# Pool's long subtractions issued in two or three pieces, in a cross-attention and mixture-of-experts kernel

## The chip, the cores and the metric

The kernel runs on one core of a Trainium2 chip. The metric is device time in microseconds (us), the median of several executions of the whole program. The core has five engines that work side by side and meet at semaphores: TensorE (PE in the profile; PEld is its weight load), VectorE (DVE), ScalarE (ACT), GpSimd (POOL, called Pool here) and SyncE (SP), which here only issues DMAs.

## The reference

Shapes: x is 32 batches of 56 rows of 128; the context is 32 batches of 1500 rows of 128; 16 heads of 64. All data are float32.

```
x = x + attention(layernorm(x), context)          # no norm on the context
  q, k, v = xn Wq^T, context Wk^T, context Wv^T   # per head
  out     = softmax(q k^T / 8) v                  # 56 x 1500 scores per batch and head
  result  = out Wo^T + bo
x = x + ffn(layernorm(x))
  shared  = silu(x gate^T) * (x up^T) down^T      # hidden 352
  probs   = softmax(x gate_w^T); the two best of 8 experts, their weights scaled to sum 1
  routed  = sum over the two experts of weight * ffn_expert(x)
```

## The kernel before, in words

**Products in two parts.** TensorE multiplies in a rounded float32 format (F32R). To keep precision, each operand is held as a high part (the value rounded) and a low part (the value less its high part), and each product is three matmuls: high by high, high by low, low by high. For the context (in two layouts, ctxT and ctx) and for A (the queries of one batch already multiplied by the key weights, 896 columns), Pool makes both parts: `round_hi` (line 411) and `rest_lo` (line 414, the subtraction). For the softmax weights ScalarE makes the high part (pT_hi, line 964) and VectorE the low part (pT_lo, line 1107).

**Steps.** A batch has 896 rows of scores (16 heads by 56 queries) in 7 tiles of 128. One step is one tile; two batches make a pair of 14 steps (n = 0 to 13), and there are 16 pairs. The order of each engine is written out by hand: every engine has a function `step(k, n)` for pair k and step n, and `turns` calls it, unrolled for the first two pairs and the last, in a loop for the thirteen between. In a step
- TensorE makes the scores S of tile n (lines 644 to 646, three thirds of 500 columns), multiplies some earlier weights with the context (`values`, lines 665 to 667, into Ups) and transposes the weights of tile n-1 (line 682, in three parts, each needing the normalised third and a free bank, that is the pT_lo of the tile before);
- VectorE takes the maxima of S (line 1130), sums and reciprocals (1117, 1119), and pT_lo; between these it runs the small instructions of the router, which are spread over the steps (`beside`);
- ScalarE takes the exponentials (line 950) and pT_hi, and copies half of the finished Ups to U (`copy_U`, lines 972 and 973) in steps 5 and 12;
- Pool normalises the weights of tile n in three instructions (line 574), each with the reciprocal that VectorE made.

**Pool's other work** stands ahead of the normalisation in fixed steps, u being the batch of the pair and i the step of the batch: i = 0 rounding of the next batch's ctxT, i = 1 its subtraction (`split_T_lo`), i = 2 rounding and subtraction of A (`split_A`), i = 3 rounding of ctx, i = 4 its subtraction. In pair steps: ctxT subtraction in 1 and 8, A in 2 and 9, ctx in 4 and 11. The router's Newton steps (lines 472 and 474) stand in steps 10 and 12, its scatter (two indirect DMAs, line 495) in step 12. Each context comes through one raw buffer: after a subtraction Pool waits for its end and releases the buffer (`raw_free`), and SP then starts the next load. TensorE waits for the subtractions at the first tile of a batch (`ctxT_split`, `A_split`) and ahead of the first context chunk (`ctx_split`, steps 5 and 12).

**Around the loop.** At the start, for batch 0, Pool makes the ctxT parts and four subtractions of 224 columns for A, while VectorE normalises x in 15 tiles (line 1079). In step 1 of the first pair VectorE also casts two 112x112 tables (tri_r and ones_r, lines 1144 and 1145). After the last pair come the shared expert, the last rows of the router (the normalised row, line 1261, waits for the scatter before it), the routed experts, gathered by DMA, and the sum.

Of the kernel before, what the change touches and what calls it, by code (L numbers as in the profile page):

```python
# [18 lines left out]
B, NQ, D, M = 32, 56, 128, 1500  # L19
SCALE = DH ** -0.5  # L20
EPS = 1e-5
ROWS = HEADS * NQ
TILES = ROWS // P
KP, KC = 125, 12
QUADS, CQ = 3, 4
THIRD = M // 3
# [45 lines left out]
def build_kernel(nc, x_tok, ctx, ctxT, wq, wk, wv, woT, bo, gate_wT, guT, dT, out):  # L72
    with ExitStack() as st:
        def sb(stack, name, shape, dt=F32):
            return stack.enter_context(nc.sbuf_tensor(name, shape, dt))
# [4 lines left out]
        def sem(name):  # L80
            return st.enter_context(nc.semaphore(name))
# [27 lines left out]
        ctxT_hi, ctxT_lo, ctx_hi, ctx_lo, A_hi, A_lo = ([None, None] for _ in range(6))  # L109

        with ExitStack() as early:
# [5 lines left out]
            raw = sb(early, "raw", [P, KC * D])  # L118
# [80 lines left out]
        ctxT_split, ctx_split, A_split = sem("ctxT_split"), sem("ctx_split"), sem("A_split")  # L199
# [50 lines left out]
        def first(k):  # L250
            return isinstance(k, int) and k == 0
# [16 lines left out]
        def after_two(k):  # L268
            return not (isinstance(k, int) and k < 2)
# [133 lines left out]
        def _(pool):  # L403
            def held(sem, value):

                if not isinstance(value, int) or value > 0:
                    pool.wait_ge(sem, value)
                    pool.sem_inc(pool_held, 1)

            def round_hi(out, in_):  # L410
                nc.gpsimd.tensor_scalar(out, in_, 1.0, 1.0, ALU.mult, ALU.mult).then_inc(pool_hi, 1)

            def rest_lo(out, in_, hi):
                return nc.gpsimd.tensor_tensor(out, in_, hi.bitcast(F32), ALU.subtract)  # L414

            def split_T_hi(b, u, loads):
                pool.wait_ge(raw_loaded, 16 * loads)
                held(s_ready, 3 * TILES * (b - 1))
                round_hi(ctxT_hi[u][:], raw[:, 0:M])  # L420

            def split_T_lo(u, his):
                pool.wait_ge(pool_hi, his)
                rest_lo(ctxT_lo[u][:], raw[:, 0:M], ctxT_hi[u][:]).then_inc(ctxT_split, 1)

            def split_A(k, u, his):
                pool.wait_ge(A_copied, AEV * k + AEV)
                held(s_ready, 3 * TILES * (2 * k + u - 1))
                src = A_raw[:, u, :, :].rearrange("p h q -> p (h q)")
                round_hi(A_hi[u][:], src)  # L430
                pool.wait_ge(pool_hi, his)
                rest_lo(A_lo[u][:], src, A_hi[u][:]).then_inc(A_split, 1)

            nc.gpsimd.memset(eps[:], EPS).then_inc(eps_ready, 1)
            nc.gpsimd.memset(ident[:], 0.0).then_inc(ident_zero, 1)
# [20 lines left out]
            for j in range(AEV):  # L456
                pool.wait_ge(A_copied, j + 1)
                heads = slice(j * HPE, j * HPE + HPE)
                rows = slice(j * HPE * NQ, (j + 1) * HPE * NQ)
# [3 lines left out]
            def residual(q):  # L463
                pool.wait_ge(res_loaded, 16 * q + 16)
                pool.wait_ge(loaded_rows, 32)
                nc.gpsimd.tensor_tensor(x_res[:], x_res[:], bo_rows[:], ALU.add).then_inc(res_ready, 1)
# [10 lines left out]
            def second_row(q):  # L477

                if isinstance(q, int) and q == 0:
                    pool.wait_ge(tables_ready, 6)  # L480
                held(x2_ready, q + 1)
                nc.gpsimd.tensor_copy(xw[:, 1, 0:D], xw[:, 0, 0:D]).then_inc(ids_copied, 1)
                nc.gpsimd.tensor_copy(xw[:, :, IDCOL:IDCOL + 1].bitcast(I32), ids[:, :, bass.ds(q, 1)]).then_inc(ids_copied, 1)
# [5 lines left out]
            def scatter(q):  # L489
                pool.wait_ge(xs_cleared, 32 * (TQ + 1))  # L490
                pool.wait_ge(ids_copied, 2 * q + 2)
                pool.wait_ge(weights_ready, q + 1)
                held(slots_ready, q + 1)
                for c in range(2):
                    pool.indirect_dma_start(out=xs_dram, out_offset=bass.IndirectOffsetOnAxis(ap=slot_at[:, c:c + 1], axis=0),
                                            in_=xw[:, c, :], in_offset=None).then_inc(xs_sent, 16)
# [30 lines left out]
            def step(k, n):  # L527
                u, i = n // TILES, n % TILES
                b, nu = 2 * k + u, 1 - u
                if n == 12 and after_two(k):  # L530
                    scatter(k - 2)
                if n == 5 and not first(k):
                    residual(k - 1)
                if n == 0 and after_two(k):
                    second_row(k - 2)
                if n == 1 and after_two(k):
                    keep(k - 2)
                if no_next(k) and n == STEPS - 2:
                    pool.wait_ge(A_made, AEV * PAIRS)
                    pool.wait_ge(x2T_kept, PAIRS - 2)  # L540
                    for c in range(4):
                        x2_round(c)
                last_batch = no_next(k) and u == 1
                his = 3 * b + 1 if not last_batch else 3 * b - 1
                loads = 2 * b + 1 if not last_batch else 2 * b
                if not last_batch:
                    if i == 0:
                        split_T_hi(b + 1, nu, loads + 1)
                    if i == 1:
                        split_T_lo(nu, his + 1)  # L550
                        pool.wait_ge(ctxT_split, b + 2)
                        pool.sem_inc(raw_free, 1)
                    if i == 2:
                        split_A(k + u, nu, his + 2)
                if i == 3:
                    pool.wait_ge(raw_loaded, 16 * (loads + 2))
                    held(pv_done, 2 * b - 2)
                    round_hi(ctx_hi[u][:], raw[0:KP, :].rearrange("p (c d) -> p c d", c=KC))
                if i == 4:
                    pool.wait_ge(pool_hi, his + 3)  # L560
                    rest_lo(ctx_lo[u][:], raw[0:KP, :].rearrange("p (c d) -> p c d", c=KC), ctx_hi[u][:]).then_inc(ctx_split, 1)
                    pool.wait_ge(ctx_split, b + 1)
                    pool.sem_inc(raw_free, 1)
                if n == 10 and not first(k):
                    newton(k - 1, 0)
                    newton(k - 1, 1)
                if n == 12 and not first(k):
                    newton(k - 1, 2)
                g = k * STEPS + n
                held(rec_done, g + 1)  # L570
                pr = probs[n % 2]
                for t in range(3):
                    c = slice(t * THIRD, t * THIRD + THIRD)
                    nc.gpsimd.tensor_scalar(pr[:, c], pr[:, c], rec_sum[:, n % 2:n % 2 + 1], 1.0, ALU.mult, ALU.mult).then_inc(norm_done, 1)  # L574
# [49 lines left out]
            for r in range(SL):  # L624
# [3 lines left out]
                    in_=y_sb[r % YB][:], in_offset=None).then_inc(y_sent[r % YB], 16)  # L628
# [893 lines left out]
```

## Time and profile before

| what | value |
|---|---|
| three runs | 1528.51, 1530.19 (median), 1532.14 us |
| profiled execution | 1528.5 us, its span 1526.8 us |
| granted TensorE clock, mean | 0.991 of full speed |
| busy 0 to 60 us: PE, DVE, ACT, POOL | 49.83, 40.83, 31.78, 34.05 us |
| busy 200 to 1290 us (1090 us) | 1086.82, 826.46, 698.18, 747.99 us |
| busy 1380 to 1440 us | 45.67, 41.27, 28.25, 34.61 us |

The span is the time from the first instruction to the last in one profiled execution. Busy times are per engine and overlap each other. In a timeline, a row gives the start and the length of an instruction or of several alike (x3), and in brackets how long the engine had been idle before it and what ended that wait; rows of neighbouring instructions may overlap by some tens of nanoseconds, since an engine takes up the next one while the one ahead still writes. "issue" means that the profile shows nothing that was waited for.

### The profile page before, as it was taken

What the parts mean: (1) busy time and instruction counts of PE and PEld (TensorE: products, weight loads), DVE (VectorE), ACT (ScalarE), POOL (GpSimd) and SP (SyncE); (2) the same over time, 40 slices, a digit from 0 to 9 for tenths busy, and PEclk for the clock granted to TensorE, in tenths of its full rate; (3) what the DMA queues carried; (4) which work ended last, traced back from release to release, by engine and by line L of the source; (5) the groups of instructions that cost most, each with busy time, mean ns of one, the idle gap of its engine ahead of it and who ended that gap; (6) DMA issues with size and microseconds to landing.
All of it is one profiled execution on the core that took longest, in us unless ns stands there. A gap on an engine that the chain in (4) does not pass through costs nothing.

```text
span 1526.8 us, 31353 instructions
## 1 busy us (share of the span) xinstructions
PE 1482.2 (97%) x8994; PEld 1334.6 (87%) x8994; DVE 1142.6 (75%) x2774; ACT 956.5 (63%) x2413; POOL 1000.5 (66%) x1149
## 2 busy tenths in 40 slices
PE   7999999999999999999999999999999999997896
PEld 6889898898989899999989898989989898987796
DVE  6776777777786877777787868777787868776776
ACT  4766665656565666656566666656565666655474
POOL 4676766757576667767575767676675757669243
PEclk9999999999999999999999999999999999998998
DMA  8555111101100111101111011111011101131123
GB/s 162 86 97 97 57 42 45 39 27 43 43 29 35 46 40 46 40 25 42 43 43 36 31 40 46 40 46 40 23 43 43 40 30 40 41 110 58 30 65 106
DMA packets 62289, 77.78 MB, mean 51 GB/s; under 512 B 19424, under 2 KB 50384, under 8 KB 62240
## 3 DMA queue, kind: packets, MB, share of 16 engines
q1 hardware_dynamic: 60096, 73.01, 17.2%
q0 software_dynamic: 2144, 4.16, 0.8%
q8 instruction: 25, 0.41, 0.1%
q14 instruction: 24, 0.20, 0.0%
HBM read 63.24 MB, written 13.91 MB: 51 GB/s over the span
## 4 chain that ended last, share of the span: by engine, by line
PE 91%; DVE 3%; POOL 2%; DMA 2%; issue 1%; ACT 1%; SPq 0%; POOLq 0%; DVEq 0%; ACTq 0%
PE turned L682 19%; PE Ups L665 10%; PE S L644 10%; PE Ups L667 10%; PE Ups L666 10%; PE S L646 9%; PE S L645 9%; PE misc L697 3%; PE misc L709 3%; PE Ups L841 1%; PE turned L822 1%; DMA x_by_rank<-xw,slot_at 1%; PE S L812 1%; PE S L814 1%; PE S L813 1%
## 5 line engine op out<-in xcount | busy, mean ns | idle before, releaser
L950 ACT ACTIVATE probs<-S,small 128x500 f32<-128x500 f32 x672 | 450.1, 673 | 444.6 <-DVE small L1134 444.6
L574 POOL TENSOR_SCALAR probs<-probs,small 128x500 f32<-128x500 f32 x672 | 447.7, 683 | 384.1 <-DVE small L1119 366.7
L1107 DVE TENSOR_TENSOR pT_lo<-turned,pT_hi 125x512 fp32r<-125x512 f32 x672 | 450.5, 684 | 198.7 <-ACT pT_hi L964 197.9
L1130 DVE TENSOR_REDUCE small<-S 128x1 f32<-128x500 f32 x672 | 450.0, 676 | 105.3 <-PE S L646 103.1
L964 ACT ACTIVATE pT_hi<-turned 125x512 fp32r<-125x512 f32 x672 | 377.0, 602 | 43.3 <-PE turned L682 39.7
L682 PEld LDWEIGHTS turned<-ident,probs 128*125 128x125 f32 x2688 | 329.1, 188 | 20.9 <-POOL probs L574 8.1
L682 PE MATMUL turned<-ident,probs 128*125 128x128 f32 x2688 | 334.1, 273 | 7.8 <-DVE pT_lo L1107 4.6
L665 PE MATMUL Ups<-pT_hi,ctx_hi 125*128 125x512 f32 (+1 forms) x768 | 284.1, 370 | 1.7 <-issue 0.9
L667 PE MATMUL Ups<-pT_hi,ctx_lo 125*128 125x512 f32 (+1 forms) x768 | 281.4, 366 | 0.0
L644 PE MATMUL S<-ctxT_hi,A_hi 128*128 128x500 f32 x672 | 279.3, 416 | 2.0 <-POOL A_lo L414 1.7
L666 PE MATMUL Ups<-pT_lo,ctx_hi 125*128 125x512 f32 (+1 forms) x768 | 279.2, 364 | 0.0
L646 PE MATMUL S<-ctxT_hi,A_lo 128*128 128x500 f32 x672 | 260.6, 388 | 0.0
L645 PE MATMUL S<-ctxT_lo,A_hi 128*128 128x500 f32 x672 | 260.1, 387 | 0.0
L665 PEld LDWEIGHTS Ups<-pT_hi,ctx_hi 125*128 125x128 f32 x768 | 144.6, 188 | 27.0 <-issue 8.8
L666 PEld LDWEIGHTS Ups<-pT_lo,ctx_hi 125*128 125x128 f32 x768 | 145.4, 189 | 19.1
L667 PEld LDWEIGHTS Ups<-pT_hi,ctx_lo 125*128 125x128 f32 x768 | 144.4, 188 | 17.4
L646 PEld LDWEIGHTS S<-ctxT_hi,A_lo 128*128 128x128 f32 x672 | 126.0, 187 | 25.5
L644 PEld LDWEIGHTS S<-ctxT_hi,A_hi 128*128 128x128 f32 x672 | 126.6, 188 | 22.2 <-issue 3.3
L645 PEld LDWEIGHTS S<-ctxT_lo,A_hi 128*128 128x128 f32 x672 | 126.9, 189 | 17.0
L950 ACT ACTIVATION_READ_ACCUMULATOR probs<-S,small 128x1 f32 x672 | 133.3, 198 | 0.0
L414 POOL TENSOR_TENSOR ctx_lo<-raw,ctx_hi 125x1536 fp32r<-125x1536 f32 x32 | 111.7, 3489 | 0.0
L414 POOL TENSOR_TENSOR ctxT_lo<-raw,ctxT_hi 128x1500 fp32r<-128x1500 f32 x32 | 109.4, 3418 | 0.1
(189 smaller groups left out, 1519.0 us busy)
## 6 DMA issues: line engine op xcount, KB each, us to landing
raw<-ctxT SPq DMA_DIRECT2D x32, 750.0 KB
raw<-ctx SPq DMA_DIRECT2D x32, 750.0 KB
x_by_rank<-template SPq DMA_DIRECT2D x14, 516.0 KB, 9.8
gu_raw<-guT SPq DMA_DIRECT2D x9, 352.0 KB, 5.1
xs<-x_by_rank SPq DMA_DIRECT2D x35, 65.0 KB, 1.9
d_raw<-dT SPq DMA_DIRECT2D x9, 192.0 KB, 5.1
y_back<-y_by_choice SPq DMA_DIRECT2D x6, 256.0 KB, 3.9
x_res<-x_tok SPq DMA_DIRECT2D x16, 56.0 KB, 7.0
```

What stands on the lines that cost most here:

```text
L574: nc.gpsimd.tensor_scalar(pr[:, c], pr[:, c], rec_sum[:, n % 2:n % 2 + 1], 1.0, ALU.mult, ALU.mult).then_inc(norm_done, 1)
L644: nc.tensor.matmul(out, A_hi[u][:, r], ctxT_hi[u][:, c], start=True, stop=False)
L645: nc.tensor.matmul(out, A_hi[u][:, r], ctxT_lo[u][:, c], start=False, stop=False)
L646: nc.tensor.matmul(out, A_lo[u][:, r], ctxT_hi[u][:, c], start=False, stop=True).then_inc(s_ready, 1)
L665: nc.tensor.matmul(out, ctx_hi[u][:, c, :], pT_hi[half][:, c, :], start=(c == 0), stop=False)
L666: nc.tensor.matmul(out, ctx_hi[u][:, c, :], pT_lo[half][:, c, :], start=False, stop=False)
L667: mm = nc.tensor.matmul(out, ctx_lo[u][:, c, :], pT_hi[half][:, c, :], start=False, stop=(c == KC - 1))
L682: mm = nc.tensor.transpose(turned[q][0:KP, j, :], probs[(n - 1) % 2][:, c:c + KP], ident[:])
L950: nc.scalar.activation(probs[n % 2][:, t * THIRD:t * THIRD + THIRD], S[:, t, 0:THIRD], ACT.Exp, bias=neg_max[:, n % 2:n % 2 + 1], accum_ou ...
L964: nc.scalar.activation(pT_hi[half][:, q * CQ:q * CQ + CQ, place * P:place * P + P], turned[q][0:KP, :, :], ACT.Copy).then_inc(hi_done, 1)
L1107: nc.vector.tensor_tensor(pT_lo[half][:, c, r], turned[q][0:KP, :, :], pT_hi[half][:, c, r].bitcast(F32), ALU.subtract).then_inc(lo_done, 1)
L1130: nc.vector.tensor_reduce(part_max[:, t:t + 1], S[:, t, 0:THIRD], AX.X, ALU.max).then_inc(pmax_done, 1)
```

## The change

A new helper `rest_parts` calls `rest_lo` once for each of several column ranges and returns the last instruction, which alone raises the semaphore. The ctxT subtraction becomes three instructions of 500 columns, the ctx subtraction three of 4 chunks (512 columns), the A subtraction two of 448 columns. The four subtractions for A of batch 0 at the start stay as they are, and so do all roundings. Waits, semaphores, their counts and the order of everything else are the same.

```diff
@@ -413,6 +413,12 @@
             def rest_lo(out, in_, hi):
                 return nc.gpsimd.tensor_tensor(out, in_, hi.bitcast(F32), ALU.subtract)
 
+            def rest_parts(out, in_, hi, parts):
+
+                for p in parts:
+                    ins = rest_lo(out(p), in_(p), hi(p))
+                return ins
+
 
             def split_T_hi(b, u, loads):
                 pool.wait_ge(raw_loaded, 16 * loads)
@@ -421,7 +427,8 @@
 
             def split_T_lo(u, his):
                 pool.wait_ge(pool_hi, his)
-                rest_lo(ctxT_lo[u][:], raw[:, 0:M], ctxT_hi[u][:]).then_inc(ctxT_split, 1)
+                thirds = [slice(t * THIRD, t * THIRD + THIRD) for t in range(3)]
+                rest_parts(lambda c: ctxT_lo[u][:, c], lambda c: raw[:, c], lambda c: ctxT_hi[u][:, c], thirds).then_inc(ctxT_split, 1)
 
             def split_A(k, u, his):
                 pool.wait_ge(A_copied, AEV * k + AEV)
@@ -429,7 +436,8 @@
                 src = A_raw[:, u, :, :].rearrange("p h q -> p (h q)")
                 round_hi(A_hi[u][:], src)
                 pool.wait_ge(pool_hi, his)
-                rest_lo(A_lo[u][:], src, A_hi[u][:]).then_inc(A_split, 1)
+                halves = [slice(0, ROWS // 2), slice(ROWS // 2, ROWS)]
+                rest_parts(lambda c: A_lo[u][:, c], lambda c: src[:, c], lambda c: A_hi[u][:, c], halves).then_inc(A_split, 1)
 
             nc.gpsimd.memset(eps[:], EPS).then_inc(eps_ready, 1)
             nc.gpsimd.memset(ident[:], 0.0).then_inc(ident_zero, 1)
@@ -558,7 +566,9 @@
                     round_hi(ctx_hi[u][:], raw[0:KP, :].rearrange("p (c d) -> p c d", c=KC))
                 if i == 4:
                     pool.wait_ge(pool_hi, his + 3)
-                    rest_lo(ctx_lo[u][:], raw[0:KP, :].rearrange("p (c d) -> p c d", c=KC), ctx_hi[u][:]).then_inc(ctx_split, 1)
+                    rows = raw[0:KP, :].rearrange("p (c d) -> p c d", c=KC)
+                    quads = [slice(c * CQ, c * CQ + CQ) for c in range(QUADS)]
+                    rest_parts(lambda c: ctx_lo[u][:, c, :], lambda c: rows[:, c, :], lambda c: ctx_hi[u][:, c, :], quads).then_inc(ctx_split, 1)
                     pool.wait_ge(ctx_split, b + 1)
                     pool.sem_inc(raw_free, 1)
                 if n == 10 and not first(k):
```

## Rows read from the trace of the kernel before

**Rows 1.** The page's first part: busy us (share of the span) and instructions.

```profile
PE 1482.2 (97%) x8994; PEld 1334.6 (87%) x8994; DVE 1142.6 (75%) x2774; ACT 956.5 (63%) x2413; POOL 1000.5 (66%) x1149
```

**Rows 2.** Waits of TensorE, 200 to 1290 us: in total, times, longest.

```profile
PE turned L682 <- POOL probs L574: 1.6, 1, 1.6
PE turned L682 <- DVE pT_lo L1107: 0.8, 1, 0.8
```

**Rows 3.** Pool's instructions grouped by line and shape: busy us, mean ns, idle before.

```profile
L414 POOL TENSOR_TENSOR ctx_lo<-raw,ctx_hi 125x1536 fp32r<-125x1536 f32 x32 | 111.7, 3489 | 0.0
...
L414 POOL TENSOR_TENSOR ctxT_lo<-raw,ctxT_hi 128x1500 fp32r<-128x1500 f32 x32 | 109.4, 3418 | 0.1
...
L414 POOL TENSOR_TENSOR A_lo<-A_raw,A_hi 128x896 fp32r<-128x896 f32 x31 | 65.2, 2104 | 2.6
...
L472 POOL TENSOR_SCALAR r_term<-r_rstd,r_half 112x1 f32<-112x1 f32 x45 | 15.1, 337 | 3.7 <-POOL r_rstd L474 3.1
...
L414 POOL TENSOR_TENSOR A_lo<-A_raw,A_hi 128x224 fp32r<-128x224 f32 x4 | 2.5, 663 | 0.2 <-POOL ctxT_lo L414 0.2
```

**Rows 4.** Timeline of Pool, start: start us, length us, work, idle before and releaser.

```profile
20.00 2.53 POOL L414 TENSOR_TENSOR A_lo<-A_raw,A_hi 128x224 fp32r<-128x224 f32 x4 [0.18 <-POOL ctxT_lo L414]
```

**Rows 5.** Timeline of Pool, steps 3 and 9 to 13 of one pair.

```profile
718.87 2.00 POOL L574 TENSOR_SCALAR probs<-probs,small 128x500 f32<-128x500 f32 x3 [1.06 <-DVE small L1119]
...
756.08 2.09 POOL L414 TENSOR_TENSOR A_lo<-A_raw,A_hi 128x896 fp32r<-128x896 f32 x1
...
758.54 2.00 POOL L574 TENSOR_SCALAR probs<-probs,small 128x500 f32<-128x500 f32 x3 [0.36 <-DVE small L1119]
...
766.34 3.51 POOL L414 TENSOR_TENSOR ctx_lo<-raw,ctx_hi 125x1536 fp32r<-125x1536 f32 x1
...
770.21 2.00 POOL L574 TENSOR_SCALAR probs<-probs,small 128x500 f32<-128x500 f32 x3 [0.36 <-POOL ctx_lo L414]
...
775.87 2.00 POOL L574 TENSOR_SCALAR probs<-probs,small 128x500 f32<-128x500 f32 x3 [0.37 <-POOL r_rstd L474]
...
781.25 2.00 POOL L574 TENSOR_SCALAR probs<-probs,small 128x500 f32<-128x500 f32 x3 [3.39 <-DVE small L1119]
```

**Rows 6.** Timeline of TensorE in the same pair.

```profile
770.91 0.49 PE L665 MATMUL Ups<-pT_hi,ctx_hi 125*128 125x512 f32 x1
...
778.52 1.55 PE L682 MATMUL turned<-ident,probs 128*125 128x128 f32 x12
```

**Rows 7.** Timeline of ScalarE in the same pair.

```profile
770.17 0.48 ACT L973 ACTIVATE U<-Ups 128x336 f32<-128x336 f32 x1
```

**Rows 8.** Timeline of Pool, start of the kernel.

```profile
31.55 3.41 POOL L414 TENSOR_TENSOR ctxT_lo<-raw,ctxT_hi 128x1500 fp32r<-128x1500 f32 x1
...
44.33 1.47 POOL L411 TENSOR_SCALAR ctx_hi<-raw 125x1536 fp32r<-125x1536 f32 x1 [1.17 <-DMA raw<-ctx]
```

**Rows 9.** Timeline of VectorE, start of the kernel.

```profile
31.57 3.46 DVE L1145 CAST ones_r<-ones 112x112 fp32r<-112x112 f32 x1
...
35.81 1.83 DVE L1130 TENSOR_REDUCE small<-S 128x1 f32<-128x500 f32 x3
...
37.75 1.28 DVE L1107 TENSOR_TENSOR pT_lo<-turned,pT_hi 125x512 fp32r<-125x512 f32 x2
```

**Rows 10.** Timeline of VectorE, after the last pair.

```profile
1383.23 1.28 DVE L1304 SCALAR_TENSOR_TENSOR r_best<-r_rest,tops,prefer 112x8 f32<-112x8 f32 x1
...
1396.71 5.89 DVE L1261 TENSOR_SCALAR xw<-x_row,r_mv,r_rstd 112x128 f32<-112x128 f32 x1 [0.71 <-DMA x_by_rank<-xw,slot_at]
```

**Rows 11.** Timeline of ScalarE, start of the kernel.

```profile
33.71 0.21 ACT L950 ACTIVATION_READ_ACCUMULATOR probs<-S,small 128x1 f32 x1
```

**Rows 12.** Timeline of TensorE, start of the kernel and last pair.

```profile
38.57 1.27 PE L682 MATMUL turned<-ident,probs 128*125 128x128 f32 x8 [1.04 <-DVE pT_lo L1107]
...
49.41 1.27 PE L682 MATMUL turned<-ident,probs 128*125 128x128 f32 x8 [1.21 <-DVE pT_lo L1107]
...
1367.48 0.70 PE L682 MATMUL turned<-ident,probs 128*125 128x128 f32 x4 [1.37 <-POOL probs L574]
```

## The prediction, made before the changed kernel was run

> **What bounds the kernel now.** I read the page first. TensorE is busy for 1482.2 of 1526.8 us and Pool for 1000.5 [rows 1], so Pool has a third of the span free, and a dearer Pool instruction costs time only where TensorE stands waiting for it. The second view was the waits of TensorE between 200 and 1290 us, some thirteen pairs of batches: two waits in all, 1.6 and 0.8 us, both in step 12 of the third pair, where Pool issues its first scatter [rows 2]. So the steady loop is bound by TensorE, one pair takes 84.5 us, and Pool's subtractions lie beside it. What is left to look at is where Pool comes close in a pair, and the start and end of the kernel, where TensorE does wait. For these I read the timelines of Pool, TensorE, VectorE and ScalarE over one pair, and over the first 60 and the last 180 us.
>
> **What the split adds.** Before, 32 subtractions of 128x1500, 32 of 125x1536 and 31 of 128x896 take 3418, 3489 and 2104 ns [rows 3]. From 896 to 1500 columns the time grows by 1314 ns, 2.18 ns a column, which leaves 2104 - 896 x 2.18 = 155 ns that do not depend on the width. Back to back, one instruction starts some 40 ns before the one ahead ends (the four of 224 columns: 4 x 663 = 2652 ns of work in 2530 ns [rows 3, 4]), so a further piece adds 155 - 40 = 115 ns. The same four give a second value without a fit: 896 columns in four pieces take 2.53 us where one piece takes 2.10, that is 0.43 / 3 = 143 ns for each cut [rows 3, 4]. I take 0.13 us: +0.26 us for a context of either kind, which gets two cuts, and +0.13 us for an A, which gets one. The lower bound is 0.115 us; the four pieces cost more than the one, so a saving is excluded. The upper bound is a whole one-column instruction, 337 ns [rows 3], thus 0.67 and 0.34 us. Over the run Pool gets 64 x 0.26 + 31 x 0.13 = 20.7 us more work. Nothing of it sends a DMA; the two releases of the raw buffer in each batch come up to 0.26 us later.
>
> **The pairs in the middle: nothing.** In each pair I follow the later ends to the next instruction that waits for something else.
> Step 9: the A subtraction ends at 756.08 + 2.09 = 758.17; the normalisation behind it starts at 758.54, released by VectorE's reciprocal [rows 5]. 0.13 us fits into these 0.37, even 0.34 does.
> Step 11: the context subtraction runs from 766.34 to 769.85, and the normalisation starts 0.36 us behind it, released by it [rows 5]; this one moves by 0.26. TensorE needs the context half at 770.91. It starts then because ScalarE's copy of U ends at 770.17 + 0.48 = 770.65 and a semaphore lies between [rows 6, 7]. The subtraction's end can move from 769.85 to 770.65 before it is the later of the two: 0.80 us of room for 0.26, and for the bound of 0.67.
> Step 12: the scatter, a Newton step and the normalisation at 775.87 follow on Pool without a break and move by 0.26 too. TensorE turns that tile from 778.52 [rows 5, 6]; the first third is done at 775.87 + 0.67 = 776.54, so there are almost 2 us of room. At 781.25 Pool waits for VectorE again and the shift is gone.
> Steps 0 to 3: the later release of the raw buffer moves the rows' load and the rounding of step 3 by 0.26 us, and the normalisation after it, at 718.87, had waited 1.06 us for VectorE [rows 5], of which 0.36 is the least seen behind a Pool instruction; 0.7 us of cover.
> If these covers went, each would cost its excess once a pair, in some 14 pairs. VectorE's router instructions that can be held up by Pool (below) meet normalisations in these steps, not subtractions, so the shorter pieces free none of them.
>
> **The start: about 1.3 us won.** In step 1, VectorE casts a 112x112 table (ones_r). It starts at 31.57, 0.02 us after Pool's context subtraction, and ends at 35.03, 0.07 us after it (31.55 + 3.41) [rows 8, 9]. So the cast waits for the Pool instruction. The Trainium skill has this in "SBUF — State Buffer", section "Who interferes with whom": VectorE in a two-port mode and GpSimd lock the shared ports for a whole instruction, and the other one blocks until it ends. By that rule the cast gets in behind the first piece; a late VectorE instruction at 1383.23 agrees (1.28 us, to the end of the Pool instruction at 1384.49), the one at 1396.71 does not: it stood 5.89 us through six Pool instructions [rows 10].
> In rows: the first piece ends near 31.55 + 1.24 = 32.8 and so does the cast, 2.2 us earlier. Not all of it reaches the path. VectorE next needs ScalarE's exponentials of step 1, whose last sum ends at 33.92 [rows 11]; a row sum and a reciprocal take some 0.5 us, so the maxima of the next tile start at about 34.5 instead of 35.81: 1.3 us. The subtractions at 37.75 follow them, and the first of these releases TensorE at 38.57 after 1.04 us of waiting [rows 9, 12]. In step 4 TensorE again waits 1.21 us for VectorE, at 49.41 [rows 12], so the chain is VectorE's all the way and the gain is carried. Pool's rounding at 44.33 waits for a DMA [rows 8] and does not come earlier, but TensorE needs that tile's normalisation only at 47.6 less 1.3 = 46.3, and has it by about 46.8, within VectorE's own lag. From step 5 TensorE runs without waits and keeps the lead. Bounds: 0 (a later wait takes it back) to 2.2 us (the whole cast); I take 1.3, the row of the maxima.
> Before that, Pool's first context and A subtractions come 0.26 us later. Their cover is VectorE, which normalises 15 tiles of x until 24.9 while TensorE's first scores end at about 24.8: taken as nothing, at most 0.3.
>
> **Two places where Pool is late already: about 0.5 us lost.** In step 12 of the third pair (1.6 us) and of the last pair (1.37 us at 1367.48) TensorE waits for the normalisation that stands behind context subtraction, scatter and Newton step [rows 2, 12]. Each wait grows by 0.26 us; bounds 0.23 and 0.67 each.
>
> **The sum.** The profiled execution took 1528.5 us, 1.7 more than its span. -1.3 + 2 x 0.26 = -0.8 us, so 1527.7 us for it. It is the lowest of the three runs shown, 1.7 us under their median of 1530.19; carried to the median the forecast is 1529.4 us.
>
> **Rivals.**
> *VectorE does not get in between pieces.* For it speaks the wait of 5.89 us through six back-to-back instructions [rows 10]; against it the one at 1383.23, and others like it. Then the cast ends 0.26 us later instead of 2.2 earlier: +0.26 + 0.52 = +0.8 us, 1531.0 us.
> *Pool becomes the bound in step 11.* If a cut costs over 0.40 us, two of them use up the 0.80 us between the subtraction's end and the U copy's, and TensorE waits for the context half in every pair. At 0.6 us a cut that is 1.2 - 0.8 = 0.4 us in 14 pairs, 5.6 us, with 2 x 1.2 at the two late places and no more than 1.3 won: 1536.9 us. Against it: no row shows a piece that costs more than 0.34.
> *The wait near the end falls otherwise.* At 1396.71 VectorE's normalised row stands 5.89 us, and TensorE with it [rows 10]. If the request meets Pool's queue at another moment it may go in after one instruction, at about 1397.1, and 5.5 us are won: 1523.9 us. Against it: what releases VectorE there is the landing of Pool's own scatter, so both move together.
> *The change does nothing at all.* The cast's gain is taken back by a later wait: +0.5 us, 1530.7 us.
>
> **Chances.** Forecast 0.62, no gain at the start 0.13, VectorE shut out 0.12, the end falling otherwise 0.07, Pool the bound 0.06. Two tenths of a percent, 3.06 us, is about what a measurement of this kernel can tell from no change; the three runs shown spread over 3.6 us. The first three cases lie within it and hold 0.87; some 0.08 of them may be measured outside, 0.05 on the faster and 0.03 on the slower side. So faster 0.12, the same 0.79, slower 0.09. The range of the likeliest case with its bounds is -1.7 to +1.3 us; with the spread of the median it becomes 1526.2 to 1532.0 us.
>
> **What would show it.** Right: the three pieces of a context at 1.2 to 1.3 us each and 3.6 to 3.8 together; the ones_r cast near 1.3 us; the pair still 84.5 us; TensorE's two waits in step 12 longer by 0.2 to 0.3 us; TensorE's transposes that started at 49.41 about 1.3 us earlier. Wrong: a wait of TensorE for Pool in every pair, a changed length of the VectorE instruction at 1396.71, or a pair that is longer by over 0.05 us.

## The result: 0.45% faster, outside the range

The changed kernel takes 1522.16 us (median of 6 runs, 1520.36 to 1526.0) against 1529.16 us of before beside it. The ratio is 0.9955, with a 95% interval of 0.9939 to 0.9971: faster by about seven us, and the interval leaves out 1. The forecast was 1529.4 us, its range 1526.2 to 1532.0 us, and "the same" had 0.79. It was wrong. The profiled execution took 1521.93 us, its span 1519.9 us; the mean granted clock of TensorE is 0.991 as before, though the stretches where it is low differ at the start and the end (below). The spans differ by 6.9 us.

Line numbers of the changed kernel are 8 to 10 higher behind the edits. The busy line answers to [rows 1]: Pool has 22.3 us more (20.7 forecast) and 159 more instructions.

```profile
PE 1478.6 (97%) x8994; PEld 1333.6 (88%) x8994; DVE 1137.2 (75%) x2774; ACT 957.8 (63%) x2413; POOL 1022.8 (67%) x1308
```

Pool's groups by shape answer to [rows 3]: busy us and mean ns behind the bar.

```profile
L414 POOL TENSOR_TENSOR ctx_lo<-raw,ctx_hi 125x512 fp32r<-125x512 f32 x96 | 120.6, 1286 | 0.0
L414 POOL TENSOR_TENSOR ctxT_lo<-raw,ctxT_hi 128x500 fp32r<-128x500 f32 x96 | 118.5, 1263 | 0.1
L414 POOL TENSOR_TENSOR A_lo<-A_raw,A_hi 128x448 fp32r<-128x448 f32 x62 | 69.9, 1148 | 2.6
```

TensorE's waits between 200 and 1290 us, two in [rows 2], are none in the changed kernel. To see where the time went I laid the start of TensorE's first score matmul of every step beside that of before and took the changes from step to step:

| stretch | changed less before |
|---|---|
| start to the first step of the second pair | +0.82 us |
| third pair, step 13 (the step behind the first scatter) | -3.24 us |
| twelve pairs from the fourth on: eleven of -0.255 on average, nearly all of it in step 13, and one of -0.07 | -2.86 us |
| last pair up to its last scores | +0.04 us |
| from there to the end | -1.6 us |

All other steps from the second pair on agree within 0.06 us. One place that the forecast priced at +0.26 us (the third pair) and one that it held to be empty (the pairs) carry 6.1 of the 6.9 us.

**The first place: Pool stood for 3.7 us ahead of its first scatter.** The two timelines of Pool at the first scatter, before and then changed (start, length, work, and in brackets how long Pool was idle and what ended it):

```profile
260.31 2.00 POOL L574 TENSOR_SCALAR probs<-probs,small 128x500 f32<-128x500 f32 x3 [0.36 <-POOL ctx_lo L414]
265.99 1.19 POOL L495 DMA_INDIRECT x_by_rank<-xw,slot_at  x1 [3.68 <-issue]
...
269.66 2.00 POOL L574 TENSOR_SCALAR probs<-probs,small 128x500 f32<-128x500 f32 x3 [0.37 <-POOL r_rstd L474]
```

```profile
261.39 2.00 POOL L584 TENSOR_SCALAR probs<-probs,small 128x500 f32<-128x500 f32 x3 [0.36 <-POOL ctx_lo L414]
263.56 1.19 POOL L503 DMA_INDIRECT x_by_rank<-xw,slot_at  x1 [0.18 <-issue]
...
267.23 2.00 POOL L584 TENSOR_SCALAR probs<-probs,small 128x500 f32<-128x500 f32 x3 [0.37 <-POOL r_rstd L482]
```

Before, the scatter waits 3.68 us for nothing that the profile shows ("issue"); changed, 0.18 us. The later scatters wait 0.16 us in both. So the wait of 1.6 us of TensorE for Pool in [rows 2] was not Pool's work being late, but this one stall of 3.5 us. The 0.8 us behind it, for VectorE's pT_lo, need the stall and VectorE's row (the second place) together: in e9 below the stall stays, the row stands behind the first pT_lo, and this wait is gone. In the DMA view of 262.5 to 266 us of the kernel before, one transfer of an instruction queue lies in the stall:

```profile
q14 instruction: 1, 0.01, 0.6%
```

In the changed kernel there is none between 261.5 and 265 us; two lie between 245 and 252 us.
**The second place: a VectorE instruction that had lost a race by 0.02 us.** VectorE in step 13 of one pair, before and then changed. The row of the router (xw, line 1261, now 1271) stands between the second and the third of the maxima.

```profile
775.32 1.32 DVE L1130 TENSOR_REDUCE small<-S 128x1 f32<-128x500 f32 x2
776.55 0.73 DVE L1261 TENSOR_SCALAR xw<-x_row,r_mv,r_rstd 112x128 f32<-112x128 f32 x1
777.20 0.67 DVE L1130 TENSOR_REDUCE small<-S 128x1 f32<-128x500 f32 x1
```

```profile
771.61 1.32 DVE L1140 TENSOR_REDUCE small<-S 128x1 f32<-128x500 f32 x2
772.85 0.34 DVE L1271 TENSOR_SCALAR xw<-x_row,r_mv,r_rstd 112x128 f32<-112x128 f32 x1
773.10 0.67 DVE L1140 TENSOR_REDUCE small<-S 128x1 f32<-128x500 f32 x1
```

Pool in the same pair of the changed kernel, beside [rows 5]:

```profile
762.63 3.78 POOL L414 TENSOR_TENSOR ctx_lo<-raw,ctx_hi 125x512 fp32r<-125x512 f32 x3
766.77 1.99 POOL L584 TENSOR_SCALAR probs<-probs,small 128x500 f32<-128x500 f32 x3 [0.36 <-POOL ctx_lo L414]
...
772.42 2.01 POOL L584 TENSOR_SCALAR probs<-probs,small 128x500 f32<-128x500 f32 x3 [0.37 <-POOL r_rstd L482]
```

The normalisation has three parts of 0.67 to 0.68 us. Before, the one at 775.87 [rows 5] begins its second part at 775.87 + 0.66 = 776.53; the row asks at 776.55, stands through that part, to 777.21, and ends at 777.28. Changed, the normalisation comes later in the step by what the two cuts cost: the row asks at 772.85, inside the first part (772.42 to 773.10), and is through at 773.19 in its bare 0.34 us. The third of the maxima, the negated maximum and pT_lo follow some 0.4 us sooner. The last parts of TensorE's transposes wait for pT_lo. TensorE before and changed:

```profile
695.62 0.49 PE L644 MATMUL S<-ctxT_hi,A_hi 128*128 128x500 f32 x1
...
778.52 1.55 PE L682 MATMUL turned<-ident,probs 128*125 128x128 f32 x12
779.91 0.26 PE L715 MATMUL misc<-ident,xw 112*128 112x112 f32 x1
780.10 0.49 PE L644 MATMUL S<-ctxT_hi,A_hi 128*128 128x500 f32 x1
```

```profile
691.95 0.48 PE L654 MATMUL S<-ctxT_hi,A_hi 128*128 128x500 f32 x1
...
774.81 1.47 PE L692 MATMUL turned<-ident,probs 128*125 128x128 f32 x12
776.12 0.26 PE L725 MATMUL misc<-ident,xw 112*128 112x112 f32 x1
776.15 0.48 PE L654 MATMUL S<-ctxT_hi,A_hi 128*128 128x500 f32 x1
```

From the transposes to the next score matmul it is 1.58 us before and 1.34 changed. None of this 0.24 us is in the list of waits: 0.08 us lie inside a row of twelve instructions (1.55 against 1.47), and 0.16 us between lines 715 and 644, for which the profile names no releaser. From 695.62 to 780.10 it is 84.48 us, changed 84.20; over nine pairs the means are 84.469 and 84.214 us.

**The start and the end.** VectorE's two casts in step 1 answer to [rows 9]:

```profile
33.31 1.32 DVE L1154 CAST tri_r<-tri 112x112 fp32r<-112x112 f32 x1
34.55 1.30 DVE L1155 CAST ones_r<-ones 112x112 fp32r<-112x112 f32 x1
```

Both now wait for one piece each, 1.32 and 1.30 us, where [rows 9] has 3.46 for the second (and the first took 0.42). Step 2 is 1.63 us shorter, but the first scores come 1.33 us later and step 0 takes 1.12 us more. TensorE's transposes of 49.41 in [rows 12], forecast 1.3 us earlier, start at 50.23. Near the end nothing changed in kind; the row that answers to the last of [rows 10]:

```profile
1390.18 5.89 DVE L1271 TENSOR_SCALAR xw<-x_row,r_mv,r_rstd 112x128 f32<-112x128 f32 x1 [0.70 <-DMA x_by_rank<-xw,slot_at]
```

### The profile page after: what moved, and what is told of

Its sections match the earlier page's. It is cut to its first block, busy times and chain, and to the rows that moved or that the text cites. A ratio compares the mean times of both kernels' runs of the same rounds, so it can differ in the third digit from the quotient of the medians.

```text
span 1519.9 us, 31512 instructions
## 1 busy us (share of the span) xinstructions
PE 1478.6 (97%) x8994; PEld 1333.6 (88%) x8994; DVE 1137.2 (75%) x2774; ACT 957.8 (63%) x2413; POOL 1022.8 (67%) x1308
## 4 chain that ended last, share of the span: by engine, by line
PE 92%; DVE 2%; POOL 2%; DMA 2%; ACT 1%; issue 1%; SPq 1%; POOLq 0%; DVEq 0%; ACTq 0%
PE turned L692 19%; PE Ups L675 10%; PE S L654 10%; PE Ups L677 10%; PE Ups L676 10%; PE S L656 10%; PE S L655 10%; PE misc L707 3%; PE misc L719 3%; PE Ups L851 1%; PE turned L832 1%; PE S L822 1%; PE S L823 1%; PE S L824 1%; DMA raw<-ctxT 1%
## 5 line engine op out<-in xcount | busy, mean ns | idle before, releaser
L414 POOL TENSOR_TENSOR ctx_lo<-raw,ctx_hi 125x512 fp32r<-125x512 f32 x96 | 120.6, 1286 | 0.0
L414 POOL TENSOR_TENSOR ctxT_lo<-raw,ctxT_hi 128x500 fp32r<-128x500 f32 x96 | 118.5, 1263 | 0.1
```

## The experiments

The theory after the first reading: two mechanisms, neither of them the subtractions' shape, but where the change puts other things. (1) A block edge in Pool's program stood at the first scatter. (2) The normalisation of step 12 moves by some 0.3 us, and VectorE's row falls on a better moment. The rival: shorter Pool instructions let other engines in, so the gain comes with the pieces.

### One part of the change at a time

e1 splits the contexts in the ctx layout only:

```
# e1_ctx_only: of the change only this
+ rest_parts(lambda c: ctx_lo[u][:, c, :], lambda c: rows[:, c, :], lambda c: ctx_hi[u][:, c, :], quads).then_inc(ctx_split, 1)
```

> Only the ctx subtractions (steps 4 and 11) are split in three; ctxT and A stay whole. Theory 1 (the shift: the split makes Pool's normalisation of step 12 some 0.3 us later, so that VectorE's normalised row, line 1261, which starts at the border between its first and second third, waits for the first alone): the row takes about 0.34 us instead of 0.73 and a pair 84.21 instead of 84.47 us; -2.8 us over the loop. Theory 2 (the short pieces let VectorE in): the pair gains too, but the ctxT and A pieces have their share, so less than 0.25 us. Both: the cast of ones_r at the start takes 3.4 us as before. Theory 3 (the 3.7 us ahead of the first scatter are a late load of Pool's instructions, and 32 more instructions ahead of it moved that load): here 18 more stand ahead of the scatter, so the wait may stay or go, and nothing else explains a change of it. Total -2 to -7 us.

Measured 0.9953 (0.9939 to 0.9967). The row takes 0.35 to 0.39 us, the pair 84.207 us, the first scatter waits 0.17 us. The cast tri_r stands 3.51 us, since the ctxT subtraction is whole.

e2 splits ctxT and A only:

```
# e2_ctxT_A_only: of the change only these
+ rest_parts(lambda c: ctxT_lo[u][:, c], lambda c: raw[:, c], lambda c: ctxT_hi[u][:, c], thirds).then_inc(ctxT_split, 1)
+ rest_parts(lambda c: A_lo[u][:, c], lambda c: src[:, c], lambda c: A_hi[u][:, c], halves).then_inc(A_split, 1)
```

> Only the ctxT and A subtractions are split; ctx stays whole, so nothing ahead of step 12's normalisation moves. Theory 1: the pair stays at 84.47 us and line 1261 at 0.73 us. Theory 2: the pair gains up to 0.25 us. Both: the casts at the start wait for one piece (1.3 us) and the third tile's scores come 1.6 us earlier. Total by theory 1: -1.6 us and whatever the first scatter's wait does (14 more instructions ahead of it); by theory 2: -3 to -4.5 us.

Measured 0.9971 (0.9961 to 0.9982). VectorE in step 13 of a pair of e2:

```profile
773.99 0.73 DVE L1269 TENSOR_SCALAR xw<-x_row,r_mv,r_rstd 112x128 f32<-112x128 f32 x1
```

The row keeps its 0.73 us and the pair its length (84.463 us), the first scatter waits 0.17 us, and step 2 is 1.96 us shorter. So the gain of the pairs hangs on the ctx split alone, which in step 11 stands ahead of that normalisation; the 3.2 to 3.3 us at the first scatter come with either part, as both put instructions ahead of it. Counted from the edits these are 12 in e1 and 20 in e2, not the 18 and 14 of the expectations.

### The two mechanisms without any split

e3 leaves all subtractions whole and puts one idle memset into step 12, behind the scatter, from the third pair on (the line that makes the unused table `scratch` is left out, here and below):

```
# e3_delay, against before
+ if n == 12 and after_two(k):
+     nc.gpsimd.memset(scratch[:, 0:260], 0.0)
```

> No subtraction is split. From the third pair on Pool writes an unused table of 128x260 (about 0.27 us) in step 12, between the scatter and the Newton step. Theory 1: as good as the split in the loop: line 1261 takes 0.34 us, a pair 84.21 us, -2.8 us in all. Theory 2: no gain, a pair 84.47 us or more. Theory 3: no instruction more ahead of the first scatter, so its wait of 3.7 us stays. Casts at the start as before.

Measured 0.9970 (0.996 to 0.998). Pool and VectorE in the same pair of e3:

```profile
775.99 0.33 POOL L569 MEMSET scratch<- 128x260 f32 x1
...
777.47 2.01 POOL L577 TENSOR_SCALAR probs<-probs,small 128x500 f32<-128x500 f32 x3 [0.37 <-POOL r_rstd L475]
```

```profile
777.92 0.34 DVE L1264 TENSOR_SCALAR xw<-x_row,r_mv,r_rstd 112x128 f32<-112x128 f32 x1
```

More work on Pool, and the pair is shorter: 84.183 us, the row 0.34. The scatter still waits 3.60 us. In the profile eleven pairs gain 0.29 us each and the third 0.3, some 3.5 us; the first step of the fourth pair takes 1.40 us back. There the granted clock is 0.57 from 274 to 278 us (1.00 in the kernel before), right behind TensorE's waits of 1.84 us for the stalled Pool and 0.29 us for VectorE. The ratio says 4.6 us; the profile is 3.2 us shorter, with 1.8 us lost at the start and 2.8 us won behind the last scores, of which more below.

e4 has 32 tiny memsets at Pool's start, as many instructions as the split puts ahead of the first scatter, and nothing else:

```
# e4_filler, against before
+ for f in range(32):
+     nc.gpsimd.memset(scratch[:, 8 * f:8 * f + 8], 0.0)
```

> No subtraction is split. Pool writes 32 unused 128x8 tables at the start, while it waits for the first context (it is idle from 3.0 to 14.9 us), which puts 32 instructions more ahead of the first scatter, as many as the split does. Theory 3: the first scatter's wait falls from 3.7 to about 0.2 us and TensorE's two waits there (1.6 and 0.8 us) go: -3.2 us, and nothing else changes (pair 84.47 us, cast 3.4 us). If that wait hangs on the split in another way: no change at all.

Measured 0.9970 (0.9958 to 0.9981). Pool at the first scatter of e4:

```profile
265.69 1.19 POOL L498 DMA_INDIRECT x_by_rank<-xw,slot_at  x1 [0.17 <-issue]
```

The stall is gone, step 13 of the third pair is 3.30 us shorter, and row and pair stay (0.73 to 0.76 and 84.483 us). No instruction of the steady part was touched. The scatter there is as much the first one as before, so its being the first is not the cause.

e5 joins the two edits:

```
# e5_filler_delay, against before
+ for f in range(32):
+     nc.gpsimd.memset(scratch[:, 8 * f:8 * f + 8], 0.0)
...
+ if n == 12 and after_two(k):
+     nc.gpsimd.memset(scratch[:, 0:260], 0.0)
```

> No subtraction is split; the 32 fillers at the start and the unused table of 128x260 in step 12 together. Theory 1 and 3 add up: no wait ahead of the first scatter (-3.2 us) and pairs of 84.2 us (-2.8 us): -6.0 us, a ratio near 0.996, nearly all that the split brought, without any split. If the split's pieces themselves matter, it stays well behind the changed kernel.

Measured 0.9969 (0.9957 to 0.998): not better than each alone, by the medians. The profile does show both, -3.22 us in the third pair and 84.176 us a pair, and 4.8 us won up to the last scores. By the ratios alone the sum would be unproved: each has an interval of some 3.5 us, and start and end vary by as much as is in question.

e6 asks whether it is an edge that comes again. It is the changed kernel with 96 memsets of one column, so that 32 + 96 = 128 instructions more than before stand ahead of the scatter:

```
# e6_after_96, against the changed kernel
+ for f in range(96):
+     nc.gpsimd.memset(scratch[:, f:f + 1], 0.0)
```

> The changed kernel with 96 one-column fillers at the start, so that 128 instructions more than before stand ahead of the first scatter. 
Measured 0.9985 (0.9976 to 0.9995). Pool at the first scatter of e6:

```profile
263.12 2.01 POOL L587 TENSOR_SCALAR probs<-probs,small 128x500 f32<-128x500 f32 x3 [0.36 <-POOL ctx_lo L415]
268.72 1.19 POOL L506 DMA_INDIRECT x_by_rank<-xw,slot_at  x1 [3.60 <-issue]
```

The stall is back at 3.60 us, with a transfer of the same instruction queue beside it, while the pair keeps 84.208 us. With 0 instructions more (before, e3, e7, e9) it stalls, with 12 (e1), 20 (e2) and 32 not, with 128 again. In all five kernels that stall, a transfer of 8 KB on q14 starts 2.0 us before the scatter; in the eight others the last one starts 7 us or more before it. That fits blocks of 128 instructions, or of 64. The Trainium skill, in "Advanced Engine Details and Errata", section "ISA Cache", has engines keep their instructions in two cache lines of 16 KB, 256 instructions each, whose size can be set. Loading in such blocks agrees with these runs.
e7 delays the normalisation by another length, with a sum of two rows (112x128) in the memset's place:

```
# e7_delay_460, against before
+ if n == 12 and after_two(k):
+     nc.gpsimd.tensor_tensor(scratch[0:PT, 0:D], bo_rows[:], bo_rows[:], ALU.add)
```

> No subtraction is split; in step 12 Pool adds two constant tables of 112x128 (about 0.42 us) instead of writing a table (0.27). Theory 1 by its mechanism: the first third of the normalisation ends later than line 1261 begins, at about 776.97 on the clock of before, and the row waits until there: 0.5 us, between the 0.73 and the 0.34 seen so far, and a pair gains less than 0.25 us, about 0.15. If any later start of the normalisation gives the full gain, 0.34 and 84.2 us. The first scatter's wait stays at 3.6 us.

Measured 0.9976 (0.9966 to 0.9987). Pool and VectorE in the same pair of e7:

```profile
777.07 2.01 POOL L577 TENSOR_SCALAR probs<-probs,small 128x500 f32<-128x500 f32 x3 [0.37 <-POOL r_rstd L475]
```

```profile
777.41 0.42 DVE L1264 TENSOR_SCALAR xw<-x_row,r_mv,r_rstd 112x128 f32<-112x128 f32 x1
```

The row asks 0.34 us into the first part, and ends at 777.83, 0.08 us behind that part's end (777.75). Before, it ended 0.07 us behind the part in which it asked (777.28 against 777.21). These two phases show the row held until that part's end. In the changed kernel (773.19 against 773.10) and in e3 (778.26 against 778.15) it asks so late in the part that its bare 0.34 us end there anyhow; they agree, but do not test it. The Trainium skill's "SBUF — State Buffer", section "Who interferes with whom", says that the engine that comes second blocks for the other's whole instruction. Before and e7 agree with that for a single instruction. The stall ahead of the first scatter stays, at 3.78 us. The expected gain of 0.15 us was too low: the pair is 84.211 us, so a row of 0.42 us is as good as one of 0.34, and of the 0.39 us that the long row cost VectorE the last 0.25 reached TensorE.

### Moving the row instead of Pool

e9 is the cleanest test of the second mechanism: Pool's program is that of before, and the row is issued one place later.

```
# e9_row_moved, against before
- if (n, place) == (13, 1):
+ if (n, place) == (13, 2):
      dve.wait_ge(r_rstd_ready, NEWTON * (k - 1) + NEWTON)
      row_normalised(k - 1)
```

> No split; VectorE's normalised row (row_normalised in the loop) is issued one place later in step 13, behind the second pT_lo instead of behind the second of the maxima. Pool's program is the one of before. Theory A (the 0.25 us of each pair is the row standing behind a third of Pool's normalisation): the row now meets an idle Pool, so 0.34 us instead of 0.73, the pair 84.21 instead of 84.47 us, and 11 to 13 x 0.25 = 3 us less in all: ratio 0.998, 1527.3 against 1530.4 us. Theory B (the gain of a pair comes from the pieces of the subtraction themselves or from Pool's later normalisation as such): the pair stays 84.47 us, ratio 1.000. Under both the wait of 3.6 us ahead of the first scatter stays.

Measured 0.9965 (0.9952 to 0.9979). VectorE in the same pair of e9:

```profile
776.91 0.68 DVE L1107 TENSOR_TENSOR pT_lo<-turned,pT_hi 125x512 fp32r<-125x512 f32 x1
777.51 0.34 DVE L1261 TENSOR_SCALAR xw<-x_row,r_mv,r_rstd 112x128 f32<-112x128 f32 x1
```

The row takes 0.34 us beside an idle Pool, and the pair 84.214 us, which is the changed kernel's to the nanosecond. Theory A holds; the rival that the pieces themselves (or Pool's delay as such) bring the pair's gain falls. The scatter's stall of 3.75 us stays, as expected, but the third pair is 0.78 us shorter, as the wait for pT_lo behind the stall is gone. The ratio is lower than 0.998; in the profile 3.5 us were won behind the last scores (below).

### Toward a better kernel

e8 and e11 take the changed kernel and issue, after the last pair, Pool's copies of the last row (second_row) ahead of four calls that subtract weights (six instructions). e8 also moves slot_rows from place 1 of step 11 to place 3 of step 10.

```
# e11_tail, against the changed kernel (e8_best has it too)
  gu_rest(4)
+ second_row(PAIRS - 1)
  for e in range(5, 7):
      d_rest(e - 4)
      gu_rest(e)
- second_row(PAIRS - 1)
# e8_best also
- if (n, place) == (11, 1):
+ if (n, place) == (10, 3):
      slot_rows(k - 2)
```

> The changed kernel with two instructions moved: after the last pair Pool's copies of the router's row (second_row) stand after the first two weight subtractions behind the scatter, not after eight more instructions, so that Pool pauses where VectorE asks; and VectorE's cast of the slots goes from step 11, beside the maxima, to the end of step 10. Expected: line 1261 after the last pair takes under 1 us instead of 5.89 and TensorE's wait of 6.9 us shrinks by some 5 us; step 12 gets about 0.17 us shorter in thirteen pairs (-2.2 us). Ratio to before near 0.991. If the wait of 5.89 us is no matter of Pool's queue, it stays, and the ratio is near 0.994.

> The changed kernel with one edit: after the last pair second_row is issued ahead of four subtractions of weights instead of behind them. If the normalised row near the end stands because Pool's subtractions follow one another without a break, and VectorE's row has a gap when Pool itself waits for the row, it takes 0.5 us instead of 5.89, the stretch after it moves by 5.4 us, and the ratio is 0.9955 - 5.4 / 1530 = 0.992. If the row waits for something else, the ratio stays 0.9955.

Measured: e8 0.9911 (0.9895 to 0.9928), 1517.33 us; e11 0.9916 (0.9903 to 0.993), 1517.12 us. VectorE and Pool near the end of e11:

```profile
1389.28 0.49 DVE L1271 TENSOR_SCALAR xw<-x_row,r_mv,r_rstd 112x128 f32<-112x128 f32 x1 [0.58 <-DMA x_by_rank<-xw,slot_at]
```

```profile
1387.86 1.82 POOL L510 TENSOR_TENSOR gu_lo<-gu_raw,gu_hi 128x352 fp32r<-128x352 f32 x2
1389.94 0.29 POOL L490 COPY xw<-xw 112x128 f32<-112x128 f32 x1 [0.26 <-DVE xw L1271]
```

Pool now waits for the row itself, behind 1387.86 + 1.82 = 1389.68, and the row ends at 1389.77: 0.49 us in place of 5.89. TensorE's wait for it falls from 6.9 to 1.4 us. Moving slot_rows changed no step, so the 2.2 us expected of it did not come.

e10 leaves the split out and has the edits of e9, e4 and e11 on the kernel before.

```
# e10_unsplit_all, against before
+ if (n, place) == (13, 2):            # the row, as e9
+ for f in range(32):                  # the memsets, as e4
+     nc.gpsimd.memset(scratch[:, 8 * f:8 * f + 8], 0.0)
  gu_rest(4)
+ second_row(PAIRS - 1)                # as e11
```

> No split; three edits that aim at the three places found: the row one place later (as in the run above), 32 memsets of 128x8 at Pool's start (the wait ahead of the first scatter), and, after the last pair, the copies of the last normalised row on Pool (second_row) ahead of four subtractions of weights instead of behind them. If the split is worth only what it does to these places, the three edits without it give 3.0 + 3.3 + 5.4 = 11.7 us: ratio 0.992, some 1518.5 us, and the last row takes 0.5 instead of 5.89 us. If the split gives something of its own, at least 2 us more are left, that is 0.9935 or worse.

Measured 0.9908 (0.9893 to 0.9923), 1516.65 us. Pair 84.214 us, first scatter 0.17 us, last row:

```profile
1390.22 0.34 DVE L1264 TENSOR_SCALAR xw<-x_row,r_mv,r_rstd 112x128 f32<-112x128 f32 x1 [2.46 <-DMA x_by_rank<-xw,slot_at]
```

Without a single subtraction in pieces this is as fast as the best kernel with them; the three intervals overlap for the most part. Whatever the split gives beyond the two shifts is less than these runs can tell. All three kernels beat both the kernel before and the changed one.

## Why the prediction was wrong, step by step

**What the split adds: right.** 22.3 us forecast as 20.7. By the medians three pieces of ctx take 3.78 us where one took 3.49, of ctxT 3.70 for 3.42, two halves of A 2.25 for 2.10: 0.14 to 0.15 us for each cut, taken as 0.13.

**The pairs in the middle, "nothing": this step failed.** No cover was exceeded; the room in steps 9, 11 and 12 was as read. The failure is the sentence that VectorE's router instructions "meet normalisations in these steps, not subtractions, so the shorter pieces free none of them". It asked only what the pieces free, not what moves when a normalisation moves. The row at 776.55 had its 0.73 us in plain sight, against a request 0.02 us behind a part's start. The move of 0.26 us, worked out for that normalisation in that very step, was checked against TensorE alone. It was worth 2.9 us, on the side that the forecast took as empty.

**Two places where Pool is late, "Each wait grows by 0.26 us": failed at the third pair, and with the wrong sign.** I read a wait of TensorE for Pool as the sum of what Pool does ahead of it. Its largest piece was an idle 3.68 us with the word "issue", beside 0.16 us at every later scatter. A wait with no releaser in the profile is not a fixed amount, and a change of the number of instructions may move it. It gave back 3.2 us. In the last pair TensorE's wait for Pool rose from 1.37 [rows 12] to 1.66 us, 0.29 where 0.26 was forecast, and the wait behind it, for VectorE, fell from 1.49 to 1.01.

**The start, "about 1.3 us won": right mechanism, too large, and hidden.** The pieces let the casts in as said, and step 2 was 1.63 us shorter. But the profile of before had a start that no other run shows: its score matmuls of step 0 take 0.39 us each, those of all twelve other profiles 0.62 us through most of the step. In the changed kernel the granted clock there is 0.50 of full speed, which is 1.2 GHz, behind 3.25 us without work on TensorE. In e11 the matmuls are as long and the row says 1.00, but the trace of e11 has no entry of the clock before 28.4 us, so this 1.00 is no reading; whether the clock was low there is not shown. The window of 24 to 26 us, of the changed kernel and of e11 (window, length, TensorE's busy us and matmuls, granted clock, share and rate of DMA):

```profile
24.00:26.00 2.00, 1.99 (x5) 0.50 0.97 277
```

```profile
24.00:26.00 2.00, 2.00 (x6) 1.00 0.97 282
```

The time from the first scores to the second pair, a fairer measure, is 0.1 us over the profile of before (the median of five kernels with the ctxT split, -0.7 to +0.4) and 0.9 us without it (six of the seven kernels, 0.8 to 0.9, and e1 with 2.45): so 0.8 us, where 1.3 was said.

**The sum** therefore missed -3.5 us (the scatter, +0.26 turned to -3.24) and -2.9 us (the pairs). The carry of the profiled execution to the median by 1.7 us was harmless. The further 1.6 us lie behind the last scores, a stretch that differs by 0 to 3.5 us between profiles of kernels that have the same work there; its granted clock differs too. Before, it is 0.50 from 1369 to 1373 us; in e9 it is 1.00 throughout:

```profile
1369.00:1373.00 4.00, 3.33 (x12) 0.50 0.25 89
```

```profile
1369.00:1373.00 4.00, 4.00 (x26) 1.00 0.00 2
```

With the columns as above: 12 matmuls at the lower level (1.2 GHz) against 26 at the higher one (2.4 GHz). The two windows do not hold the same instructions, as the last scores start 2.0 us earlier in e9, so they show the levels and not the loss. The loss shows from the start of the last step's scores to the next wait that both have, TensorE's 0.90 us with the word "issue". Before, that takes 18.55 us, with a clock of 0.50 for 6.8 of them. Changed, it takes 17.27 us, with 3.4 at 0.50: 1.28 of the 1.6 us. But in e6, e8 and e11, which have the changed kernel's work there, it takes 18.63, 17.25 and 16.63 us, with 6.8, 3.4 and 0 us at 0.50. So these profiles give no ground to credit it to the split; why the clock falls in one of them and not in another stays open.

**The range and the rivals.** The step from the bounds (-1.7 and +1.3 us, which around 1530.19 give 1528.5 to 1531.5) to 1526.2 and 1532.0 is not worked out; the measured time lies outside both. VectorE was not shut out by the pieces. Pool did not become the bound. The wait of 5.89 us near the end did not move by the change, as argued there. That another wait gives way was no rival of mine, and it was the one that decided.

## What to carry to other kernels

When an edit shifts an instruction, list every instruction of an engine that it can hold up and that asks within one instruction's length of it, and work out its wait at the new phase: the free cover downstream is only half of the question. Treat a wait that the profile gives to no releaser as movable, and look for an instruction transfer beside it before costing anything on top of it; some idle instructions at the start (32 in e4) show on the chip whether it moves. And before crediting the shape of a change, run its side effects alone: here a memset, a list of fillers and a row issued one place later gave what the split gave.

## What had not been expected of the hardware

- A VectorE row of 0.34 us takes between 0.34 and 0.76 us beside back-to-back parts of 0.67 us in the pairs of the loop. Where its wait shows (before, e7), it ends 0.07 to 0.08 us behind the part in which it asks. Near the end the same row stood 5.89 us through six back-to-back Pool subtractions, and only a pause of Pool let it in (0.49 us in e11). Why it gets in between two parts in one place and not in the other stays open.
- More instructions made the kernel faster: one memset of 0.33 us a pair, with no use, took 0.29 us off each pair (84.469 to 84.183 us).
